# Value matmuls one score matmul earlier in five of sixteen slots of an attention loop

## The diff under test

The tile behind which a slot's value matmuls stand is read from a table. In slots 0, 4, 8 and 12 it stays the last, in the slots with a spare use it stays the third, and in the others (1, 7, 11, 13 and 15) it becomes the second. Both attentions use it.

```diff
+VALUES_AFTER = [TILES - 1 if slot % GROUP == 0 else 2 if slot in [u[0] for u in SPARE_USES] else 1
+                for slot in range(SLOTS)]
...
-                            if c == (TILES - 1 if slot % GROUP == 0 else 2):
+                            if c == VALUES_AFTER[slot]:
                                 value_products(st, par, on, slot)
```

## What the kernel has to compute

```python
x = x + attn_a(layernorm(x))    # 16 heads of 8, S = 512, position bias
x = x + ffn(layernorm(x))
x = x + attn_b(layernorm(x))    # 16 heads of 8, no bias
x = x + ffn(layernorm(x))

# an attention, cut down
scores = einsum('bhqd,bhkd->bhqk', q * scale, k) + bias
attn = softmax(scores)
y = einsum('bhqk,bhkd->bhqd', attn, v) @ Wo + bo
```

## The kernel as it stood

| | |
|---|---|
| time, median of 3 runs | 2909.56 us (2903.56 to 2909.91) |
| profiled execution, its own time | 2904.85 us |
| its span | 2903.0 us |
| TensorE (matmul) busy | 2326.5 us, 80% |
| VectorE busy | 1769.6 us, 61% |
| ScalarE busy | 1739.7 us, 60% |
| GpSimd busy | 1315.2 us, 45% |
| exponentials, L659, first and second attention | 574.6 us each, 1024 of 599 ns |
| value matmuls, L550, first and second attention | 274.8 and 270.0 us, 2048 each |

### Profiler output for the unedited kernel

The page is one execution under the profiler, slowest core; times in us unless marked ns, Lnnn a source line. Parts: engine busy times, 40 slices in busy tenths (PEclk is TensorE's granted clock), DMA queues, the critical chain, the costliest instruction groups (busy, mean ns, idle before and its releaser), DMA issues. The chain is left out here.

```text
span 2903.0 us, 56217 instructions
## 1 busy us (share of the span) xinstructions
PE 2326.5 (80%) x14892; PEld 1142.6 (39%) x14893; DVE 1769.6 (61%) x3240; ACT 1739.7 (60%) x3947; POOL 1315.2 (45%) x1535
## 2 busy tenths in 40 slices
PE   1389998999999865999724999999999987498983
PEld 0122222222222255888721222222222226488873
DVE  4477787787778263223465788788888845322234
ACT  0167777777777613566411787878788772255641
POOL 1257777777776537470652121212222101747156
PEclk9999999999999957999965899999999996699997
DMA  7443543543544022232324344453545412223234
GB/s 196 110 93 79 129 101 81 131 94 86 127 93 94 17 84 89 84 113 59 93 52 118 80 123 108 95 128 86 133 93 131 100 34 76 79 90 108 68 86 120
DMA packets 335248, 280.43 MB, mean 97 GB/s; under 512 B 47288, under 2 KB 318488, under 8 KB 335128
## 3 DMA queue, kind: packets, MB, share of 16 engines
q1 hardware_dynamic: 318760, 245.60, 33.9%
q0 software_dynamic: 16384, 33.59, 3.7%
HBM read 153.20 MB, written 123.95 MB: 95 GB/s over the span
## 5 line engine op out<-in xcount | busy, mean ns | idle before, releaser
L817 DVE TENSOR_REDUCE aa_row_max<-aa_a_ps 128x2 f32<-128x1024 f32 x512 | 601.8, 1219 | 201.4 <-PE aa_a_ps L564 193.7
L817 DVE TENSOR_REDUCE ab_row_max<-ab_a_ps 128x2 f32<-128x1024 f32 x512 | 601.8, 1219 | 167.8 <-PE ab_a_ps L564 163.2
L659 ACT ACTIVATE aa_probs<-aa_b_ps 128x512 f32<-128x512 f32 x1024 | 574.6, 599 | 203.6 <-PE aa_b_ps L580 198.3
L659 ACT ACTIVATE ab_probs<-ab_b_ps 128x512 f32<-128x512 f32 x1024 | 574.6, 599 | 160.3 <-PE ab_b_ps L580 153.9
L1365 ACT ACTIVATE f_hiddenT<-f_up_ps,f_small_cols 128x128 f32<-128x128 f32 x1192 | 340.0, 368 | 228.3 <-PE f_down_ps L1320 214.1
L739 POOL TENSOR_TENSOR aa_probs<-aa_probs,aa_band 128x576 f32<-128x576 f32 x256 | 359.6, 1405 | 182.6 <-ACT aa_probs L659 182.6
L580 PE MATMUL aa_b_ps<-aa_q_stack,aa_k_stack 99*128 99x512 bf16 x1024 | 368.7, 395 | 53.5 <-ACT aa_probs L659 31.9
L580 PE MATMUL ab_b_ps<-ab_q_stack,ab_k_stack 99*128 99x512 bf16 x1024 | 366.5, 392 | 54.7 <-ACT ab_probs L659 32.1
L1240 POOL DMA_INDIRECT f_row_space<-results_dram,f_slot_of x256 | 243.9, 953 | 306.3 <-DMA results_dram<-f_ys 229.8
L1311 PE MATMUL f_up_ps<-f_xsT,f_w_now 128*128 128x128 f32 x2384 | 341.4, 288 | 25.0 <-DVE f_w_now L1511 22.3
L1311 PEld LDWEIGHTS f_up_ps<-f_xsT,f_w_now 128*128 128x128 f32 x2384 | 303.2, 199 | 43.1 <-issue 26.0
(11 more groups left out here) (245 smaller groups left out, 2300.6 us busy)
## 6 DMA issues: line engine op xcount, KB each, us to landing
f_xs<-sorted_dram SPq DMA_DIRECT2D x298, 64.0 KB
results_dram<-f_ys SPq DMA_DIRECT2D x298, 64.0 KB
aa_q_parts_dram<-aa_q_parts SPq DMA_DIRECT2D x48, 384.0 KB
aa_k_stack<-aa_k_parts_dram SPq DMA_DIRECT2D x96, 192.0 KB
aa_q_stack<-aa_q_parts_dram SPq DMA_DIRECT2D x96, 192.0 KB
ab_q_parts_dram<-ab_q_parts SPq DMA_DIRECT2D x48, 384.0 KB, 7.1
ab_k_stack<-ab_k_parts_dram SPq DMA_DIRECT2D x96, 192.0 KB
ab_q_stack<-ab_q_parts_dram SPq DMA_DIRECT2D x96, 192.0 KB
```

The lines of the kernel that those rows point to most:

```text
L659: nc.scalar.activation(probs[:, slot % (2 * GROUP), c, :], b_ps[:, c % 2, :], ACT.Exp).then_inc(exp_done, 1)
L817: nc.vector.reduce_max(by_head[:, GROUP * g + 2 * i:GROUP * g + 2 * i + 2, c], a_ps[:, 2 * i:2 * i + 2, :], AX.X).then_inc(max_taken, 1)
```

## Measured

Slower: a run takes 0.66% more time than it did.

The kernel takes 2925.0 us (median of 4, 2923.06 to 2930.39) against 2906.63 us before (4 runs, 2903.56 to 2909.91). The ratio is 1.0066, with a 95% interval of 1.0045 to 1.0087: 18.4 us more. The forecast was 2921 us, within 2905 to 2936.

A forecast was written before the change was run, and what follows sets the result against it. The prediction took score matmuls and exponentials, holding each other through two score banks, as the attention loops' bound. Losses of 0.24 + 0.12 = 0.36 us in each of 32 batches add 11.5 us, giving 2921 us, between 2905 and 2936.

The forecast's parts named there:

- No gain from the move: Slot 15: idle time only moves from the fourth exponential to the third; the fourth starts at 530.58 instead of 530.53.
- Slot 1, 0.24 us, by a later fourth exponential: Slot 1: fourth exponential at 538.17 instead of 537.85, next slot's second score at about 538.90 instead of 538.66: 0.24 us lost.
- Slots 7 and 11, 0.02 to 0.09 us each and mostly hidden: Slots 7 and 11, counted with 15: each costs 0.02 to 0.09 us, mostly hidden.
- Slot 13, 0.16 us, partly taken up by the wait for VectorE in slot 1: Slot 13: loses some 0.16 us as slot 1 does, part taken up by TensorE's 0.74 us wait for VectorE in slot 1.
- Slot 15, nearly nothing: Slot 15: counted with slots 7 and 11 at 0.02 to 0.09 us each, mostly hidden.
- The sum: Both attentions: 0.24 + 0.12 = 0.36 us for each of 32 batches, 11.5 us in all.
- The way to a gain that was named: Five slots: values fill the wait before the third score; 0.2 us each in 32 batches gives back 32 us, 2878 us; faster 0.15.

The follow-up runs named there:

- its halves: Two runs against the kernel before: only slots 1 and 13 moved, 2914.17 us, ratio 1.0041; only slots 7, 11 and 15 moved, 2911.24 us, ratio 1.0025.
- the maxima first: All five slots moved, with maxima matmuls ahead of the first score in slots 8, 12 and 14, against the kernel before: 2916.54 us, ratio 1.0042.
- its control: The kernel before, no slot moved, with maxima matmuls ahead of the first score in slots 8, 12 and 14: 2904.3 us, ratio 0.9998.

## Review

### Why the forecast came out right, and where its parts missed

**The main cause.** A slot is one head: four score matmuls on TensorE, each followed by an exponential on ScalarE, with two banks between them. Moving a slot's value matmuls ahead of the third score shortens nothing and delays what comes after. The third exponential is now the late one, with 0.71 us of idle time ahead of it. The next slot's first score shares a bank with it and waits 0.47 us for it, the maxima matmuls stand behind that first score, and the second score stands behind the maxima. From its second score to the next slot's, a moved slot takes 3.03 or 3.04 us wherever it stands; before it was 2.77 in slot 1, 2.84 in slot 13, 2.87 in slots 7 and 11, and 3.04 to 3.11 in slot 15. Over a batch, some of it comes back and the change costs 0.48 us in each attention; for 32 batches that is 15.4 us, if all were alike, of the 18.4 us measured.

In slots 7 and 11 the maxima alone are the cost. ScalarE stood 0.71 us before as well, only ahead of the fourth exponential, and from fourth to fourth exponential slot 7 takes 2.88 us instead of 2.87. With all five slots moved, but the maxima matmuls issued ahead of the first score in the slots behind 7, 11 and 13, the third exponential was just as late and slots 7 and 11 took 2.87 us again; the kernel took 2916.54 us, and 2904.3 with that order of the maxima alone. In slot 1 it is ScalarE: it had stood only 0.44 us there, now stands 0.71, and the fourth exponential starts 0.27 us later. This is read from the rows and wasn't tried alone. In slot 13 ScalarE had stood 0.65 us, and both play a part.

The Trainium skill, PSUM — Partial Sum Buffer, section Engine vs sequencer instructions, says that matmuls start and complete in program order. The trace agrees: the maxima came out at 2101.92 us, behind the first score, which had waited 0.47 us; and when they were issued ahead of it they started right behind the scores before.

**No gain from the move: right.** The forecast had the fourth exponential of a moved plain slot 0.05 us later than before. In slot 7 of the second attention it comes 2.88 us after that of the slot before, instead of 2.87: 0.01 us later.

**Slot 1, 0.24 us, by a later fourth exponential: right.** The next slot's second score came 3.03 us after its own instead of 2.76, 0.27 us more, in the batch that was worked through, and the mean of 12 batches is 0.26 us more in both attentions (2.77 to 3.03). With slots 1 and 13 alone moved the kernel took 2914.17 us against 2904.81, a ratio of 1.0041 (1.0025 to 1.0057).

**Slots 7 and 11, 0.02 to 0.09 us each and mostly hidden: too small, and hidden in three cases of four.** Each takes 0.16 us more in each attention (2.87 to 3.03 or 3.04). Slot 11's comes back in slot 12, which is 0.16 and 0.14 us shorter. Slot 7's comes back in the first attention, where the wait for GpSimd's band ahead of slot 8's values fell from 0.42 to 0.26 us on average; in the second attention slot 8 takes 3.03 us as before, and nothing there gives it back. With slots 7, 11 and 15 alone moved the kernel took 2911.24 us against 2904.81, a ratio of 1.0025 or 7.3 us, of which the longer slots account for 5.0 (0.13 and 0.18 us a batch in the two attentions).

**Slot 13, 0.16 us, partly taken up by the wait for VectorE in slot 1: right in kind, wrong in the place and for the first attention in the amount.** It takes 0.19 us more (2.84 to 3.03). The wait of 0.74 us in slot 1 of the first attention stood as before. With slots 1 and 13 alone moved, slot 15 was 0.16 us shorter in the first attention, but slot 0 was 0.15 us longer, so nothing was won; in the second attention slot 15 was 0.23 us shorter and slot 0 only 0.03 longer. With all five moved, slots 15 and 0 give back 0.01 us in the first attention and 0.16 in the second.

**Slot 15, nearly nothing: right** in this order of work. From its second score to the next slot's it is 3.04 us before and 3.03 after (first attention), since the maxima of slot 0 took 0.77 us before, in two pairs with a wait for VectorE between them, and 0.39 after: the shift was used up in that wait. The rows before, with TensorE's weight loads (PEld) for the second pair:

```profile
531.02 0.09 PEld L564 LDWEIGHTS aa_a_ps<-aa_k_strip,aa_q_strip 28*128 28x128 bf16 x2 [0.29 <-DVE aa_row_max L817]
...
530.64 0.77 PE L564 MATMUL aa_a_ps<-aa_k_strip,aa_q_strip 28*128 28x512 bf16 x4
531.35 0.39 PE L580 MATMUL aa_b_ps<-aa_q_stack,aa_k_stack 99*128 99x512 bf16 x1
```

With the maxima matmuls ahead of the first score in slots 8, 12 and 14 the five moves did show 0.17 us between slots 14 and 0, against the same order without the moves.

**The sum.** The forecast was 0.36 us for each batch, 11.5 us. Measured it was 0.48, 15.4 us if all batches were alike, and 12.9 us added up over both loops. In the first attention slots 1 and 13 make up nearly all of it (0.26 and 0.19, where 0.24 and 0.12 were counted); in the second slot 7's 0.16 comes on top, and slots 15 and 0 give as much back. The other 3 to 6 us were not in the forecast; in the profiled executions the first attention's slots 3 to 6 took 6.9 us more over 16 batches, and that depends on the clock, as told below. Whether the change brings this about is not shown. That 2921 us lies only 4 us from the measured 2925 is in part luck: it was added to 2909.56 us, the median of three runs, and with a fourth run the median of the kernel before is 2906.63.

**The way to a gain that was named**, 32 us from values that fill the wait ahead of the third score, did not come: the wait was filled, and 0.71 us of idle time stood one exponential earlier.

### What to carry to other kernels

Here two engines hand two buffers back and forth, and moving a block of work within their loop moved the wait and did not remove it; where the wait had been short, it made it longer. In such a loop, ask first whether the loop gets shorter. Then look at what stands in program order behind the instruction that now waits: work that used to lie in the shadow of another engine can come out of it, as the maxima did here. A cost at one place can be given back at the next wait, as slot 11's was in slot 12, so measure from landmark to landmark over the whole period, and compare each edit with a control that has only the other edit.

### What the runs showed of the hardware that was not expected

In the first attention the matmuls of slots 4 and 5 run at the lower clock in some batches. Windows of TensorE after the change (us, busy time and matmuls, granted clock, DMA share, GB/s):

```profile
546.00:552.00 6.00, 5.86 (x38) 1.00 0.02 4
552.00:555.00 3.00, 1.28 (x10) 0.88 0.00 0
555.00:558.00 3.00, 3.00 (x14) 0.50 0.00 0
558.00:561.00 3.00, 3.00 (x8) 0.50 0.00 0
561.00:566.00 5.00, 4.71 (x35) 0.99 0.00 0
```

The clock falls to 0.50, which is the level of 1.2 GHz, in a stretch in which TensorE waited 0.58 us for an exponential and then 0.83 us for GpSimd:

```profile
553.27 0.88 PE L582 MATMUL aa_b_ps<-aa_q_stack,aa_k_stack 99*128 99x512 bf16 x2 [0.58 <-ACT aa_probs L661]
554.99 1.91 PE L552 MATMUL aa_o_ps<-aa_probs,aa_v_pairs 128*18 128x512 f32 x8 [0.83 <-POOL aa_probs L743]
```

The value matmuls then take 1.91 us instead of 1.05. From the second score of slot 3 to that of slot 6 a batch took 11.3 to 11.4 us without such a fall and 12.7 to 14.3 with it; the second attention, without the band, took 10.5 to 10.6 us. This is of the 12 batches in the middle, without the first and the last. Of these, in the first attention, 7 were of the long kind before, 9 with the change and with each of its halves, and 6 and 7 with the maxima first and in its control. Over all 16 batches this stretch took 192.3 us before, 199.2 with the change, 199.6 and 199.0 with its halves, and 191.2 and 191.0 with the maxima first and in its control. One traced execution of each is too few to say whether the order of the values causes it. The mean granted clock over a whole execution is on record for each one: 0.916 to 0.919 in the four with the change, 0.917 to 0.921 in its halves, and 0.918 to 0.924 in 24 of the kernel before. So a slightly lower clock goes with the change; where in the kernel it was lost is seen in the traced executions alone.
